# A four-layer mixture kernel: the first weight maxima, one GpSimd product and one ScalarE copy change places, and seven filler matmuls go

## The edit

Four edits, each to the order of one engine's stream. On GpSimd `mixed_bias(0)` comes ahead of `split_low(1)`. On ScalarE `input_high(0, 0)` comes ahead of `split_high(3)`. On VectorE `largest_weights(0)` comes behind `first_diagonal`, `attention_shares(1)`, `mixed_bias_low(0)`, both `block_diagonals(0, ...)` and `keep_attention(1)`. On TensorE seven of the filler matmuls between `turn_attention(0)` and `cond_turned(0, 0)` are left out; two stay. The computation is the same.

```diff
@@ GpSimd
             constants()
             split_low(0)
+            mixed_bias(0)
             split_low(1)
-            mixed_bias(0)
             split_low(2)
             split_low(3)
@@ ScalarE
             mixed_bias_high(0)
             split_high(2)
+            input_high(0, 0)
             split_high(3)
-            input_high(0, 0)
             logits_low(0, 0)
@@ VectorE
             attention_less_largest(1)
             keep_attention(0)
-            largest_weights(0)
             first_diagonal(0)
             first_diagonal(1)
             attention_shares(1)
@@
             block_diagonals(0, 0)
             keep_attention(1)
             block_diagonals(0, 1)
+            largest_weights(0)
             weight_scales(0)
@@ TensorE
             turn_attention(0, free=None)
-            warm_up(2)
+            warm_up(1)
             repeat_attention(0, free=(att_dve[0], 0, 5))
-            warm_up(2)
+            warm_up(1)
             mix_first(0, free=None)
             mix_first(1, free=None)
-            warm_up(3)
             turn_attention(1, free=(diag0_ok, 0, 2))
-            warm_up(2)
             cond_turned(0, 0, free=(att_dve[1], 0, 3))
```

## What the kernel has to compute

```python
h = gelu(embedding @ W0 + b0)
h = gelu(h @ W1 + b1)
att = softmax(h @ W2 + b2)                      # (samples, 8)
agg_w = einsum('bk,koi->boi', att, weight)      # one 32x32 matrix for each sample
agg_b = att @ bias_k
out = einsum('boi,bih->boh', agg_w, x) + agg_b[:, :, None]
```

```python
ws = max(max(abs(W), axis=1), 127e-8) / 127
Wq = clip(round(W / ws), -127, 127)
```

## The kernel as it stood

| what | value |
|---|---|
| time, median of 3 runs | 157.66 us (157.41 to 158.22) |
| the profiled execution's own time | 156.64 us |
| its span on the slowest core (core 7) | 154.8 us |
| spans of the 8 cores | 150.7 to 154.8 us |
| busy share of TensorE, VectorE, ScalarE, GpSimd | 89%, 74%, 66%, 49% |
| longest wait of VectorE for the first group of weights | 3.2 us |
| granted TensorE clock, 40 slices | 9 tenths or more in all |
| mean busy share of the DMA engines, in tenths of 40 slices | 3999999903996500875787895576040055001023 |

### One profiled run, no edit

One profiled execution on the slowest core, in us unless ns is written; L12 is line 12 of the kernel. 1 busy time (PEld: TensorE's weight loads), 2 busy tenths in 40 slices (PEclk: granted clock), 3 DMA queues, 4 the chain that ended last, 5 costly groups with the idle time before them and its releaser, 6 DMA issues.

```text
span 154.8 us, 2806 instructions; the slowest of 8 cores (150.7 to 154.8 us)
## 1 busy us (share of the span) xinstructions
PE 138.4 (89%) x809; PEld 100.0 (65%) x809; DVE 114.3 (74%) x402; ACT 101.7 (66%) x211; POOL 75.6 (49%) x85
## 2 busy tenths in 40 slices
PE   0587599999999999999996799987999999999991
PEld 0442559788888879877664476754575677668770
DVE  5012976789597969799988989698989969728461
ACT  3182403439989998788399788797986976841310
POOL 5035625481993745542133665454694474194300
PEclk9999999999999999999999999999999999999999
DMA  3999999903996500875787895576040055001023
GB/s 43 203 205 280 371 331 309 324 28 104 193 313 150 197 0 9 264 194 129 231 117 149 284 161 95 129 145 157 4 93 0 0 37 131 0 0 68 1 84 119
DMA packets 21553, 21.87 MB, mean 141 GB/s; under 512 B 11680, under 2 KB 14051, under 8 KB 21539
## 3 DMA queue, kind: packets, MB, share of 16 engines
q1 hardware_dynamic: 21539, 21.70, 55.4%
HBM read 18.11 MB, written 1.06 MB: 124 GB/s over the span
## 4 chain that ended last, share of the span: by engine, by line
PE 52%; DMA 14%; DVE 12%; ACT 9%; SPq 5%; issue 5%; POOL 1%; DVEq 0%; ACTq 0%; POOLq 0%
DMA wd<-whole 6%; PE X L1824 6%; DMA late<-in_wgu 5%; PE X L1679 4%; PE YA L315 4%; PE YA L316 3%; PE YA L317 3%; PE G L1786 3%; PE U L1786 3%; ACT wgu L718 3%; DMA late<-in_wd 3%; PE HB L1739 3%; DVE down_am L1063 2%; ACT whole L734 2%; PE YB L315 2%
## 5 line engine op out<-in xcount | busy, mean ns | idle before, releaser
L524 POOL TENSOR_TENSOR w_both<-wslot,w_both 128x648 fp32r<-128x648 f32 (+1 forms) x12 | 18.8, 1577 | 15.7 <-ACT w_both L704 15.6
L575 POOL TENSOR_TENSOR late<-gu 128x344 f32<-128x344 f32 x16 | 14.7, 921 | 14.2 <-ACT gu L818 10.4
L560 POOL TENSOR_TENSOR x<-x,bias 128x512 f32<-128x512 f32 x12 | 15.4, 1291 | 3.9 <-PE X L1679 3.9
L1786 PE MATMUL G<-wgu,q_t 128*128 128x344 bf16 x64 | 12.0, 309 | 2.4 <-DVE gu L1299 2.3
L1786 PE MATMUL U<-wgu,q_t 128*128 128x344 bf16 x64 | 12.0, 309 | 0.6 <-DVE gu L1312 0.6
L751 ACT ACTIVATE c_hi<-X 128x512 fp32r<-128x512 f32 x8 | 4.8, 598 | 11.3 <-PE X L1679 9.8
L315 PE MATMUL YA<-w_both,c_hi 128*128 128x512 f32 x24 | 11.2, 465 | 0.0
L315 PE MATMUL YB<-w_both,c_hi 128*128 128x512 f32 x24 | 11.1, 461 | 0.0
L1824 PE MATMUL X<-wd,q_t 128*128 128x512 bf16 (+1 forms) x44 | 10.8, 380 | 0.0
L818 ACT ACTIVATE gu<-gu,s 128x344 f32<-128x344 f32 x16 | 9.2, 577 | 2.2 <-DVE gu L1299 2.2
L704 ACT ACTIVATE w_both<-wslot 128x648 fp32r<-128x648 f32 (+1 forms) x12 | 8.7, 742 | 2.8 <-PE YA L317 1.7
(11 more groups left out here) (257 smaller groups left out, 412.8 us busy)
## 6 DMA issues: line engine op xcount, KB each, us to landing
wslot<-in_w SPq DMA_DIRECT2D x8, 324.0 KB, 7.1
late<-in_wgu SPq DMA_DIRECT2D x10, 256.0 KB, 7.9
wgu_s<-scales SPq DMA_DIRECT2D x4, 344.0 KB, 8.7
wslot<-in_w SPq DMA_DIRECT2D x4, 328.0 KB, 3.8
wgu_s<-in_wgu SPq DMA_DIRECT2D x5, 256.0 KB, 10.2
x<-in_x SPq DMA_DIRECT2D x4, 256.0 KB, 6.9
bias<-in_bias SPq DMA_DIRECT2D x3, 256.0 KB, 4.4
wslot<-in_b SPq DMA_DIRECT2D x3, 256.0 KB, 7.6
```

The source lines that it names most:

```text
L524: g.tensor_tensor(lo, wslot[n % WSLOTS][:, 0:w], hi.bitcast(fp32), ALU.subtract).then_inc(w_lo_ok, 1)
L560: g.tensor_tensor(x[:, t, :], x[:, t, :], bias[l][:, :], ALU.add).then_inc(xb_ok[l], 1)
L575: g.tensor_tensor(hh[t % 2][:, c * ICH:(c + 1) * ICH], gu[:, c % 2, 1, :], gu[:, c % 2, 0, :], ALU.mult).then_inc(h_ok, 1)
L1786: last = mm(bank[b][:, 0:ICH], q_t[t % 2][:, k, :], wgu[:, k, at:at + ICH], start=(k == 0), stop=(k == KH - 1))
```

## Timing with the edit

Slower: a run takes 1.6% more time than it did.

The changed kernel takes 159.42 us (159.15 to 160.53, 4 runs) against 157.53 us (156.91 to 158.22) for the kernel before: ratio 1.0163, 95% interval 1.0113 to 1.0213. It is slower; 155.5 us was forecast.

A forecast was written before the change was run, and what follows sets the result against it. The prediction took a serial chain through VectorE to bound the kernel where the change acts. A gain of 3.5 us less 1.4 us lost, about 2.1 us off, gave 155.5 us, with a range of 153.7 to 157.5.

The forecast's parts named there:

- The fillers only fill waits that vanish: TensorE's start: the filler matmuls taken out were said to fill only waits that the change removes; no time given.
- The postponed split of piece 3 and the reduction give back 1 us at most: Behind the first high input: ScalarE's and GpSimd's split (about 0.7 and 1.5 us) and VectorE's 1.28 us reduction return at most 1 us.
- The share products may be held until about 15.2 us: VectorE's two tiny share products, behind one GpSimd split of about 1.5 us, would be held until about 15.2, not 20.36 us.
- Layer 0's first logits come 3 to 4 us earlier: Start of layer 0: first input some 4.5 us earlier, at most 1 us given back, so first logits 3 to 4 us earlier.
- An earlier start is mostly kept: From start to end: TensorE is at 9 tenths in nearly all slices behind the start, so its earlier start mostly lasts.
- the third to a half that I took as lost: Share of the start's gain lost before the end, through full DMA engines and layer-2 weights: 1.4 of 3.5 us.
- The strongest way to the other side: Weights arrive as before, saved time becomes waits, later first maxima delay a weight group by up to 1.3 us: about 158.7 us.

## Looking back

### Why the prediction was wrong

The main cause: TensorE's clock came up about 7 us later on core 7 (at 29.7 us instead of about 23), because the change took away matmuls that nobody needed for their results. With the seven fillers left out of the old kernel and nothing else changed, the kernel took 159.77 us against 157.24, a ratio of 1.019 (1.013 to 1.026), where the whole change made 1.016 (1.011 to 1.021). On that core the changed kernel's eight matmuls of an input took 1.91 us both times, the second time until 28.8 us, against 1.05 us at their fast level, which the old kernel had on all its cores by the second input. 512 columns started every 0.43 us up to 29.7 us and every 0.23 us afterwards, the levels of 1.2 and 2.4 GHz. This agrees with the Trainium skill, TensorE: Matmul & The Clock Gate, Part 1, by which the slow clock is the default that activity releases, and slow matmuls of 512 columns start 426.7 ns apart.

Step by step:

- "The fillers only fill waits that vanish" is the step that failed. The wait for the diagonals did vanish, but others didn't, and the fillers' work was not to fill them but to bring the clock up. Between the second mixing matmuls (15.46 to 17.05 us) and the next turn of the attention at 17.91 the changed kernel's TensorE now stood idle, and again for about 1 us ahead of the first input.
- "The postponed split of piece 3 and the reduction give back 1 us at most" was mis-sized as a delay and wrong in its effect. The first logits started 1.00 us behind the end of the first input on core 7 of the old kernel, and 2.95 us behind it in the changed one, because ScalarE and GpSimd split the weight piece only then: 2 us. TensorE sits idle for 1 to 2 us of it. With the fillers put back and that split left late, the first input ran fast, the clock fell (granted 0.66 between 20 and 30 us) and the kernel still took 159.61 us, ratio 1.017. With eight fillers in that hole it took 156.49 us, ratio 0.998. So there were two causes: without the fillers the clock stays down, and with them it falls again on six of eight cores in the hole of the split. With only the split order put back the kernel was still at 159.00 us, ratio 1.013. Only with both put back was the loss gone (157.47 us, ratio 0.997).
- "The share products may be held until about 15.2 us" was mis-sized. VectorE's two tiny products took 3.04 us, from 14.86 to 17.90, beside two splits of GpSimd that end at 17.74; in the old kernel it was 2.79 us beside two splits. I had counted one split ahead of them, but the second piece had landed and was split on ScalarE at 15.28, so GpSimd went on without a pause. The hold moved with the products instead of getting shorter. The reading of it as GpSimd holding VectorE is supported by other cores and runs: 0.36 us for the two products where they started ahead of the splits (cores 0, 2 and 6 of the old kernel), 1.58 us beside one split (its core 3), 4.07 us beside three splits of 4.58 us (the changed kernel with the fillers and the split order put back). No run took GpSimd's work away. So on the cores where the weights had landed early the change brought a hold that they hadn't had. The Trainium skill, GPSIMD Engine Reference, Specifications, says that GpSimd's SBUF interfaces are shared with VectorE, with contention for some of VectorE's instructions; the traces agree, with these times.
- "Layer 0's first logits come 3 to 4 us earlier": they started at 24.57 us instead of 24.73 on core 7, and as a mean of the eight cores at 24.2 us instead of 23.6, later than before. The forecast read core 7 alone, whose weights had landed late; the diagonals started 2.7 us earlier there (14.28 instead of 17.00 us) and 2.4 us earlier as a mean. The first transpose behind the routing came, as a mean of eight cores, at 30.1 instead of 27.7 us. With the seven fillers and the split order put back and three fillers more, the first logits came at 22.2 us and that transpose at 26.3 us, both 1.4 us earlier than in the old kernel: that is what VectorE's and GpSimd's moves and three fillers bring there together.
- "An earlier start is mostly kept" held in the main. In eight kernels the mean span is 124.3 to 126.3 us more than that start, over starts from 26.3 to 30.1 us. The 2.4 us lost up to there by the change are 3.2 us in the mean span and 1.9 us (159.42 less 157.53) in the time. With the clock up on all cores the start came 1.4 us earlier and the kernel was 1.0 us faster (155.55 against 156.55), the mean span 1.3 us shorter. Whether the third to a half that I took as lost is lost can't be told from one profiled execution of each kernel, in which that difference moves by 2.0 us.
- "The strongest way to the other side" was late weights. It wasn't that: with VectorE's and GpSimd's moves kept and the fillers and the split order put back, the time was that of the old kernel, and with three fillers more it was 155.55 against 156.55 us, ratio 0.994 (0.991 to 0.997).

### What to carry to other kernels

Matmuls that serve nobody's data may serve the clock: ahead of taking one out, look at how long the real ones behind it take, not at the busy share or at the granted clock alone. Whoever shortens a chain that feeds TensorE at the start should check that the engine stays active through what is left of the waits, on every core, because the slowest of eight sets the time and one that misses the clock can take the gain. A move that only opens a hole of 2 us can cost more by what the clock does behind it than by the hole.

### What the runs showed of the hardware

- The granted clock read 1.00 while matmuls ran at half speed up to 29 us in the changed kernel, and read 0.66 where the clock had been up and fell again. In these traces a start that is slow from the beginning isn't shown by this column, and the durations have to be read.
- The same program differs by core within one execution: with the fillers out of the old kernel, cores 0 and 4 were fast by the second input and ended at 148.6 and 149.8 us, while the five cores that were slow in both inputs ended at 154.3 to 156.3 us.
- A tensor_scalar of 16x16 on VectorE took 0.22 us alone (at 12.54 us in the changed kernel) and 2.91 us beside GpSimd's subtractions, while VectorE's tensor_tensor of the diagonals, two in 0.49 us at 14.28 us, started while GpSimd was busy with its product of the mixed bias and was not held.
- This hold ended within 0.2 us of the end of a split, mostly the last of those that ran back to back: the two products took 0.36 us ahead of the splits, 1.58 us beside one, 2.79 or 3.04 us beside two and 4.07 us beside three. VectorE can also get in between: with the fillers out of the old kernel the products of core 2 took 1.74 us, to the end of the first of two splits, and VectorE's next instruction, which takes 0.68 us elsewhere, then took 1.99 us.
